# Five PSUM banks instead of two for the exp scores behind the last max score

### What is the reference?

```python
def attention(x):                       # L = 512, H = 16, D = 8
    q, k, v = split_heads(x @ qkv_w.T + qkv_b)
    q, k = apply_rotary(q), apply_rotary(k)
    attn = softmax(einsum('bhqd,bhkd->bhqk', q, k) * D ** -0.5)
    return merge_heads(einsum('bhqk,bhkd->bhqd', attn, v)) @ proj_w.T + proj_b

def ffn(x):
    return (silu(x @ w_gate.T) * (x @ w_up.T)) @ w_down.T

x = x + 0.5 * ffn(layernorm(x))
x = x + attention(layernorm(x))
x = x + 0.5 * ffn(layernorm(x))
```

### What was edited?

From exp score 984 on, scores take their PSUM bank from a ring of five: the two exp banks and the three max banks, whose last readers are then behind. A score from 986 to 988 waits for all maxima, and one from 989 on for the exp five tiles back instead of two. The warm-up of the last feed-forward block, which writes a max bank, waits for all exps instead of all maxima. The list PLAN, and with it the order of instructions on each engine, stays as it is.

```diff
+WIDE = B * TILES - LEAD + 2
...
+        def exp_bank(n):
+            if n < WIDE:
+                return exp_ps[n % N_EXP]
+            return (exp_ps + max_ps)[(n - WIDE) % (N_EXP + N_MAX)]
...
                     act.wait_ge(expscore_ready, n + 1)
-                    nc.scalar.activation(probs[:, t, hs, :], exp_ps[n % N_EXP][:], ACT.Exp).then_inc(exp_done, 1)
+                    nc.scalar.activation(probs[:, t, hs, :], exp_bank(n)[:], ACT.Exp).then_inc(exp_done, 1)
...
-                        pe.wait_ge(max_done, B * TILES)
+                        pe.wait_ge(exp_done, B * TILES)
                         keep_warm(max_ps[0], WARM[st])
...
-                    wait(pe, exp_done, n - N_EXP + 1)
-                    nc.tensor.matmul(exp_ps[n % N_EXP][:], operand["k"][b % 2][head_strip(hs), g, tile(t)],
+                    if n < WIDE + N_EXP:
+                        wait(pe, exp_done, n - N_EXP + 1)
+                    elif n < WIDE + N_EXP + N_MAX:
+
+                        pe.wait_ge(max_done, B * TILES)
+                    else:
+                        pe.wait_ge(exp_done, n - N_EXP - N_MAX + 1)
+                    nc.tensor.matmul(exp_bank(n)[:], operand["k"][b % 2][head_strip(hs), g, tile(t)],
```

### What does the profiler show before the change?

How to read it: one execution, slowest core, us unless ns; L and a number is a source line. 1 busy time by engine, 2 the same in 40 slices (tenths; PEclk the granted TensorE clock), 3 DMA queues, 4 the chain that set the end, 5 groups by cost and what they waited for, 6 DMA issues and landing times. The chain is left out here.

```text
span 1116.8 us, 18629 instructions
## 1 busy us (share of the span) xinstructions
PE 1035.4 (93%) x6415; PEld 492.8 (44%) x6415; DVE 896.2 (80%) x1869; ACT 712.9 (64%) x1351; POOL 528.2 (47%) x574
## 2 busy tenths in 40 slices
PE   7778989999999999999999999999999999898896
PEld 5434334444444444444444444444444454333334
DVE  4567879888888889888988888898988888888413
ACT  2102767667676767677676767676676767676651
POOL 6444555647381845547282836456372716320200
PEclk9866999999999999999999999999999999999988
DMA  2110202020211102020201112020202011110000
GB/s 65 36 43 1 60 19 58 17 55 17 56 26 46 37 26 57 11 55 26 56 17 52 30 33 49 11 57 25 56 16 56 17 41 32 29 43 11 3 10 9
DMA packets 27325, 38.14 MB, mean 34 GB/s; under 512 B 8096, under 2 KB 9760, under 8 KB 27232
## 3 DMA queue, kind: packets, MB, share of 16 engines
q1 hardware_dynamic: 26656, 36.17, 12.5%
q10 hardware_dynamic: 576, 0.79, 0.3%
HBM read 5.34 MB, written 4.19 MB: 9 GB/s over the span
## 5 line engine op out<-in xcount | busy, mean ns | idle before, releaser
L559 DVE TENSOR_REDUCE neg_max<-max_ps 128x1 f32<-128x512 f32 x1024 | 668.6, 683 | 131.5 <-PE max_ps L708 128.5
L488 ACT ACTIVATE probs<-exp_ps 128x512 f32<-128x512 f32 x1024 | 556.3, 597 | 194.2 <-PE exp_ps L696 193.2
L708 PE MATMUL max_ps<-k_op,q_op 32*128 32x512 f32 x1024 | 326.2, 504 | 10.0 <-DVE neg_max L559 9.0
L696 PE MATMUL exp_ps<-q_op,k_op 32*128 32x512 f32 x1024 | 318.4, 497 | 17.4 <-ACT probs L488 16.3
L724 PE MATMUL pv_ps<-probs,v_aug 128*32 128x512 f32 x2048 | 274.5, 608 | 1.2 <-ACT probs L488 1.2
L696 PEld LDWEIGHTS exp_ps<-q_op,k_op 32*128 32x128 f32 x1024 | 127.1, 182 | 257.0 <-ACT probs L488 181.3
L435 POOL TENSOR_SCALAR var_eps<-mean_var 128x4 f32<-128x4 f32 x48 | 11.8, 245 | 288.4 <-DVE mean_var L623 288.4
L708 PEld LDWEIGHTS max_ps<-k_op,q_op 32*128 32x128 f32 x1024 | 129.6, 184 | 29.4 <-DVE neg_max L559 24.4
L754 PE MATMUL dense_ps<-w_downT,hid 128*128 128x128 f32 x768 | 102.5, 285 | 6.1 <-DVE hid L602 4.5
L754 PEld LDWEIGHTS dense_ps<-w_downT,hid 128*128 128x128 f32 x768 | 91.6, 194 | 21.6 <-issue 15.9
L527 ACT ACTIVATE tanh<-dense_ps 128x512 f32<-128x512 f32 x96 | 57.7, 601 | 63.6 <-PE dense_ps L747 61.6
(11 more groups left out here) (120 smaller groups left out, 1133.7 us busy)
## 6 DMA issues: line engine op xcount, KB each, us to landing
q_op<-q_hi SPq DMA_DIRECT2D x128, 64.0 KB
k_op<-k_hi SPq DMA_DIRECT2D x120, 64.0 KB
x_in<-L_attn_x SPq DMA_DIRECT2D x16, 256.0 KB, 2.7
q_op<-q_lo SPq DMA_DIRECT2D x64, 64.0 KB
out<-y_out SPq DMA_DIRECT2D x16, 256.0 KB, 2.0
k_op<-k_lo SPq DMA_DIRECT2D x60, 64.0 KB
q_op<-zeros SPq DMA_DIRECT2D x64, 16.0 KB
q_op<-max_rows SPq DMA_DIRECT2D x64, 16.0 KB
```

The lines of the kernel that those rows point to most:

```text
L488: nc.scalar.activation(probs[:, t, hs, :], exp_ps[n % N_EXP][:], ACT.Exp).then_inc(exp_done, 1)
L559: nc.vector.tensor_reduce(neg_max[x // PAIR_TILES][:, t, 4 * half + hs:4 * half + hs + 1], max_ps[m % N_MAX][:], AX_X, ALU.max, negate=Tru ...
L696: nc.tensor.matmul(exp_ps[n % N_EXP][:], operand["k"][b % 2][head_strip(hs), g, tile(t)], operand["q"][b % 2][head_strip(hs), g, :], start ...
L708: nc.tensor.matmul(max_ps[m % N_MAX][:], operand["q"][b % 2][head_strip(hs), g, tile(t)], operand["k"][b % 2][head_strip(hs), g, :], start ...
```

### How long did it take before?

| what | value |
|---|---|
| median of 3 executions (lowest to highest) | 1115.44 us (1112.85 to 1115.61) |
| profiled execution: its own time, its span | 1118.75 us, 1116.8 us |
| busy share of the span: TensorE, VectorE, ScalarE, GpSimd | 93%, 80%, 64%, 47% |
| exp (ScalarE) 128x512, mean of 1024 | 597 ns |
| exp score (TensorE) 32 x 128 by 512, mean of 1024 | 497 ns |
| in the chain of waits: last max rows landed | 1054.89 us |
| in the chain of waits: the last pv ends | 1088.38 us |
| TensorE busy, granted clock, 1060 to 1070 us | 10.00 us, 1.00 |
| the same, 1080 to 1090 us | 7.36 us, 0.53 |
| the same, 1100 to 1110 us | 7.43 us, 1.00 |

### Did it help?

Run time stayed within half a per cent, down by 0.33%.

The kernel takes 1113.36 us (median of 11 executions) against 1115.86 us for the kernel before, timed beside it (11); the ratio is 0.9967 with a 95% interval of 0.9952 to 0.9983. The profiled execution has a span of 1112.3 us (1116.8 before). Its device time, 1114.19 us, lies 0.8 us above the median of its kernel; that of the profiled execution before, 1118.75 us, lay 2.9 us above the median of its own.

What follows compares the result with a forecast made beforehand. Behind the landing at 1054.9 us, a chain of waits on TensorE was taken as the bound. Pairs 1.0, rounds 0.5 and 0.75 and small pieces make 2.4 us, 4.4 with a later clock fall; 3.7 taken: 1111.7 us, range 1108.6 to 1114.8.

Steps and rivals of the forecast that it cites:

- nothing moves until the last max rows have landed: Up to 1054.9 us the end waits for a transfer that the change leaves alone; only the stretch behind can move.
- 0.31 + 0.41 + 0.31 = 1.0 us: Between 1061 and 1074 us, three held score pairs no longer wait for the exp two back, saving about 1.0 us.
- rounds of about 2.6 us: From 1076 us, without lock-step, a round is product 0.99, first new score about 0.5 and two exps 1.09 us.
- 0.5 and 0.75: Savings in us in two rounds at full clock from 1076 us, where products started 3.37 and 3.76 us apart.
- small pieces: Unspecified small savings that, with the score pairs and two rounds, bring the sum to 2.4 us at an unchanged clock fall.
- another 2 us if the clock falls later: Last two products, 1.86 and 1.98 us instead of 0.99: a later fall saves 2 us more, 4.4 in all; somewhat likelier.
- over 0.3%: Whole kernel: faster by over 0.3% was given 0.53, within 0.3% 0.41, slower 0.06.
- the term of the waits: Behind the landing: score pairs, two last rounds and small pieces save 2.4 us if the clock falls where it did.
- the term of the clock: At the last two products: 2.4 us saved without a later clock fall, 4.4 with it, held somewhat likelier; 3.7 taken.
- The forecast's way to a slower kernel: Last feed-forward: warm-up no longer restores the clock, roughly 6 us of products double, about 1118.5 us; slower was given 0.06.

Runs made afterwards that it cites:

- the four variants: Kernel before with gaps filled, 1116.62 us; changed kernel with the old wait, 1116.51, with the ring from score 1012 only, 1115.32, or with three banks, 1112.93.

### Why was the prediction right, and how firm its size is?

**The main cause.** Behind the last max score, TensorE no longer holds back an exp score (a tile of scores that ScalarE then turns into exps) until the exp two tiles back is done. The gain comes through this wait and not through the banks: with five banks but the old wait the kernel took 1116.51 us, as the kernel before with 1116.55 us (ratio 1.0014, 0.9996 to 1.0031), and with a ring of three banks instead of five it took 1112.93 us, as the changed kernel with 1113.36 us. Among executions with the same mean granted clock (0.969) the changed kernel's span is 2.7 us shorter, 1111.5 us (mean of 6) against 1114.2 us (15); with all executions set against one line of span by clock it is 2.2 us shorter.

**Where it can act.** The prediction said that nothing moves until the last max rows have landed. This was right: they landed at 1054.50 us, and at 1054.89 us before. The eighth product of probs and v of the last batch, the first behind the landing, came 5.81 us after the transposes of these rows had begun, and after 5.94 us before; with five banks and the old wait it came after 5.83 us.

**The score pairs between the dense work.** Forecast were 0.31 + 0.41 + 0.31 = 1.0 us, from pairs of scores that took 0.74 and 0.84 us in the chain of waits where unheld pairs took 0.43. The distances between the products behind them shrank by 0.25 (3.76 to 3.51), 0.41 (4.05 to 3.64) and 0.31 us (3.70 to 3.39), 0.97 in all, and one round whose pairs had not been held stayed at 3.97 and 3.98. Here the chain could be read off directly, because TensorE had other work queued behind each held score.

**The last rounds.** Forecast were rounds of about 2.6 us, because the program's order does not change: a product stands behind two scores of the next group and waits for the fourth exp of its own. Measured were 2.67, 2.67 and 2.66 us for the last three. In the changed kernel TensorE issues four scores at once and then waits 1.16 us for ScalarE ahead of the product, so the freed wait was replaced by the next one in line, as forecast. That also says why three banks are enough. At full clock the first two of these rounds took 3.09 and 3.08 us with two banks (in the kernel before with its gaps filled by idle matmuls, where the clock fell later); the gain is 0.42 + 0.41 us. The forecast of 0.5 and 0.75 was too large in its second term, because 0.3 of the 3.37 us taken as the old round was already half clock. With the pairs this makes 1.8 us of shorter waits, where the forecast had 2.4 us; its "small pieces" of about 0.15 us were not found at full clock.

**The clock.** To its 2.4 us the forecast added another 2 us if the clock falls later, held that for somewhat likelier than not, and so took 3.7 us, or 1111.7 us. In the profiled execution the clock did fall later: the fall moved from about 1080.6 us (the slice from 1080 to 1082 us had 0.64) to just before 1084 us, and the last two products took 1.06 and 1.11 instead of 1.86 and 1.98 us. The stretch from the landing to the end of the last product shrank by 4.5 us, of which the shorter waits at full clock are 1.8 us; the other 2.7 lie where the clock was at its lower level in one of the two traces or in both. But the traces are one execution each. Over all executions the mean clock was 0.9699 against 0.9676, worth 1.6 us at the measured 0.72 us per 0.001; the scatter alone leaves 0.0011 of doubt on that difference, or 0.8 us, and the mean clock also holds the first 130 us, which the change does not touch. So it is not shown how much later fall the change gives on average.

**The size.** The ratio of 0.9967 is 3.7 us of 1115.86, just what was forecast, but its interval reaches from 1.9 to 5.4 us, and the two medians differ by 2.5 us. Whether the gain is over 0.3%, which was forecast with 0.53, is therefore not settled. That the ratio meets the 3.7 us so closely is luck in part: the term of the waits was 0.6 us too large, and the term of the clock was a weighing of two cases. One profile on each side, with 4.5 us, would have overstated the change by about 1 to 2 us.

The Trainium skill, TensorE: Matmul & The Clock Gate, section "A second HAM failure mode: psum-queue depth-cycling", says of another kernel that small idle times of TensorE while it cycles through PSUM banks made the clock swing between its two rates. This case agrees in part: the clock fell behind such gaps, and the mean clock was higher without the wait for the bank (0.9699 with five banks, 0.9713 with three, against 0.9676). But six matmuls put into the gaps of the kernel before brought its mean clock only to 0.9683 and its time nowhere (ratio 1.0002). What exactly moves the fall stays open.

**The other side.** The forecast's way to a slower kernel was a fall placed so that the warm-up (six extra matmuls of TensorE) no longer brings the clock back ahead of the last feed-forward block: 1118.5 us, though 1115.44 less 2.4 plus 6 would be 1119.0. The warm-up did grow, from 5.15 to 5.85 us, but the clock stood at 0.97 from 1094 to 1096 us and at 1.00 from then, ahead of the last feed-forward block.

### What carries over to other kernels?

Banks that fall idle in a tail are worth lending to the work that is left, but only as far as the order of the program lets it run ahead: read which wait comes next behind the one that you free, since it caps the gain (here the product's wait for ScalarE, with rounds of 2.67 us, and one further bank would have done). Where a difference of a few us lies beside a fall of the clock, compare many executions, and those with the same mean clock, and count one profile on each side as an example, not as the size. A bank control that keeps the old wait is cheap, and it settles whether a change of buffers works through the wait or through the buffers.

### What did the runs show of the hardware?

- Where the clock falls is not settled by the program alone. The 35 executions of the kernel before had mean clocks from 0.959 to 0.974. Up to the eighth product of the last batch, the kernel before, the changed one and the four variants issue the same matmuls (some into other banks), and that product starts 5.66 to 5.94 us after the transposes of the last max rows begin. Yet the clock fell right behind it in four traces, where the next step took 4.86 to 5.26 us, and stayed at 1.00 in two, where it took 3.44 and 3.46 us. The Trainium skill, TensorE: Matmul & The Clock Gate, section "What's actually happening", lists two rates, 1.2 and 2.4 GHz; the windows agree, with 0.50 or 1.00 wherever no change falls inside.
- A lower busy share of TensorE did not bring the clock down at once: in the changed kernel it was busy for 0.82 of the 2 us from 1078 us at a granted clock of 1.00, since scores that run side by side count once; the fall came just before 1084 us.
- Four scores with their operands in different strips of 32 partitions and in different banks ran side by side, all in 0.50 us from 1075.35 us. The Trainium skill, TensorE: Matmul & The Clock Gate, section "The mechanism", describes this overlap, and the trace agrees. With two banks, two exp scores ran at a time.
